# Two spherical convolutions whose first matrices are built in the stage before

### Which function is being tuned?

```python
# attention block, then the experts, then two spherical convolutions
x1 = x  + attention(groupnorm(x))
x2 = x1 + fc2(relu(fc1(groupnorm(x1))))          # one expert for each of 8 channels
x3 = x2 + sphere_conv(groupnorm(x2), w2, b2)
out = x3 + sphere_conv(groupnorm(x3), w3, b3)

def sphere_conv(x, weight, bias):
    # for each output row, 9 taps sampled bilinearly at (x_coords, y_coords) that depend on the row only
    cols = bilinear_sample(x, x_coords, y_coords)
    return einsum(weight, cols) + bias
```

### What was edited?

The tiles from which matrices are made move into an object that lives from the experts to the end; buffers of rows, pairs and outputs are laid over tiles that the earlier stages share. Units are counted through both convolutions (0 to 35). The last expert builds the first convolution's units 0 and 1, and the first convolution builds the second one's units 0 and 1 behind its own unit 17. The rows of units 0 to 2 and the doubled polar rows are asked for by SyncE beside the averages. A tile `rest` pads the new tiles to a multiple of 4096 bytes, so that what is allocated after them keeps its place.

```diff
-def group_stats(nc, mean_i, var_i, avg, ps, n, pin, t, chain, own=None):
+def group_stats(nc, mean_i, var_i, avg, ps, n, pin, t, chain, own=None, meanwhile=None):
...
+        if meanwhile is not None:
+            block.sync(meanwhile)
...
 def experts(...)
...
+                    if last and j < st_.XS:
+                        st_.load_coefs(sp, j, tab)
...
+                    if last and 0 <= s - G0 - 2 < EARLY_GROUPS:
+                        st_.high_group(act, s - G0 - 2)
...
+                    if last and s in (0, 1):
+                        for part in range(3 * s, 3 + 2 * s):
+                            st_.make_wx(dve, 0, part)
+                    if last and 0 <= s - G0 - 1 < EARLY_GROUPS:
+                        st_.build_group(dve, s - G0 - 1)
+                    if last and 0 <= s - G0 - 3 < EARLY_GROUPS:
+                        st_.low_group(dve, s - G0 - 3)
+                    if last and HT - 5 <= s:
+                        st_.make_wx(dve, 1, s - HT + 5)
...
+                    if last and 0 <= s - G0 < EARLY_GROUPS:
+                        st_.spread_group(pool, s - G0)
...
     with nc.Block() as block:
+        block.sync(st_.first_rows(0, x2, xd))
...
+class SphereTiles:
...
+        self.xw = shared.pt[:, 0:self.XS * B * W].rearrange("p (s b w) -> p s b w", s=self.XS, b=B)
+        self.y = shared.ts[0:MAXROWS * C]
...
+    def first_rows(self, conv, xin, xd):
+
+        def meanwhile(sp):
+            self.load_rows(sp, conv, 0, xin)
+            self.load_rows(sp, conv, 1, xin)
+            for b in range(B):
+                for half, r0 in enumerate((0, H - ROWS)):
+                    for k in range(2):
+                        sp.dma_start(xd[b, half * ROWS:(half + 1) * ROWS, :, k * W:(k + 1) * W],
+                                     xin[b, :, r0:r0 + ROWS, :].rearrange("c r w -> r c w")).then_inc(self.doubled, 16)
+            self.load_rows(sp, conv, 2, xin)
+        return meanwhile
...
 def sphere_conv(...)
...
+    last_built = NU + 2 if conv == 0 else NU
...
+            for k in range(2, last_built):
+                if k <= NU:
+                    low_pairs(k - 1)
+                for q in st_.of_unit(base + k):
+                    st_.spread_group(pool, q)
...
-            build(0)
             low_rows(0)
-            low_columns(0)
...
-            build(1)
             low_rows(1)
-            low_columns(1)
             low_rows(2)
...
-                if k + 2 < NU:
+                if k + 2 < last_built:
                     build(k + 2)
...
-                if k + 2 < NU:
+                if k + 2 < last_built:
                     low_columns(k + 2)
...
     group_stats(..., own[0:PO].rearrange("p b g -> p (b g)"),
+                st_.first_rows(conv + 1, xout, xd))
```

More of the change, by code:

```diff
@@ L1198, in project_mix, with experts @@
                 pm[:, 0, 0], B * GROUPS, P, t_out, g.chain, own)
-def experts(nc, ctx, x1, fc1, fc2, b2, x2, t_in, eye, t_out, shared):
+def experts(nc, ctx, x1, fc1, fc2, b2, x2, t_in, eye, t_out, shared, st_, xd, tab):
     g = Scope(nc, ctx, "ml")
+    EARLY_GROUPS = st_.groups_by[2]
+    G0 = 2
     BF = B * FH
@@ L1432, in _, with expert @@
             nc.gpsimd.memset(avg[:, :], 1.0 / P).then_inc(avg_set, 1)
-            with pool.Fori(0, C) as e:
+            def expert(e, last):
                 for s in range(HT):
@@ L1441, in _ @@
                         nc.gpsimd.tensor_tensor(xr[:, q], xr[:, q], b2t[:, :], ALU.add).then_inc(resid, 1)
+                    if last and 0 <= s - G0 < EARLY_GROUPS:
+                        st_.spread_group(pool, s - G0)
+            with pool.Fori(0, C - 1) as e:
+                expert(e, False)
+            expert(C - 1, True)
     aggr = g.sem("aggr")
     with nc.Block() as block:
+        block.sync(st_.first_rows(0, x2, xd))
         @block.vector
@@ L1456, in experts, with __init__, make_wx, load_coefs @@
     group_stats(nc, mv[:, :, 0], mv[:, :, 1], avg[:, :], ps_h[:, 0], B * GROUPS, P, t_out, g.chain)
-def sphere_conv(nc, ctx, name, xin, xd, wl, bt, own, xout, t_in, tab, t_out):
+class SphereTiles:
+    def __init__(self, nc, g, taps, shared):
+        self.nc, self.taps, self.MR, self.KY, self.GR, self.GS, self.CS, self.XS = nc, taps, MAXROWS, 3, 4, 4, 4, 3
+        self.wx = g.sb("wx", [P, 2, 4, MAXROWS, C, 3])
+        self.tmp = g.sb("tmp", [P, self.GS, self.GR, MAXROWS, C, 3])
+        self.M = g.sb("m", [P, self.GS, self.GR, MAXROWS * C])
+        self.Mp = [g.sb(f"m_{k}", [P, 2, MAXCOLS, MAXROWS * C], F32R) for k in ("high", "low")]
+        self.coef = g.sb("coef", [P, self.CS, MAXCOLS, MAXROWS, 3])
+        tiles = 2 * 4 * MAXROWS * C * 3 + self.GS * self.GR * MAXROWS * C * 4 + 4 * MAXCOLS * MAXROWS * C + self.CS * MAXCOLS * MAXROWS * 3
+        self.rest = g.sb("rest", [P, -tiles % (2 * W)])
+        self.xw = shared.pt[:, 0:self.XS * B * W].rearrange("p (s b w) -> p s b w", s=self.XS, b=B)
+        self.xq = shared.pt[:, self.XS * B * W:2 * self.XS * B * W].rearrange("p (s b w) -> p s b w", s=self.XS, b=B)
+        self.qf = shared.tq
+        self.qp = [a[:, 0:self.XS] for a in shared.qk]
+        self.y = shared.ts[0:MAXROWS * C]
+        self.wx_set, self.spread, self.built, self.high_set, self.low_set = (g.sem(k) for k in ("wx_set", "spread", "built", "high_set", "low_set"))
+        self.coef_in, self.x_in, self.doubled = g.sems("coef_in", self.CS), g.sems("x_in", self.XS), g.sem("doubled")
+        self.columns = [len(u[3]) + (u[4] is not None) for u in SPHERE_UNITS] * 2
+        self.first_col = np.cumsum([0] + self.columns[:NU]).tolist()
+        self.groups = [(k, s, min(self.GR, self.columns[k] - s)) for k in range(2 * NU) for s in range(0, self.columns[k], self.GR)]
+        self.spread_by = np.cumsum([0] + [q[2] for q in self.groups]).tolist()
+        self.groups_by = [sum(q[0] < k for q in self.groups) for k in range(2 * NU + 1)]
+    def make_wx(self, dve, conv, part):
+        wl = self.taps[:, conv]
+        if part < 3:
+            src = wl[:, :, part:self.KY * 3:3].rearrange("p (h o) y -> p h o y", h=1).broadcast_to([P, self.MR, C, self.KY])
+            self.nc.vector.tensor_copy(self.wx[:, conv, part], src).then_inc(self.wx_set, 1)
+        else:
+            k = part - 3
+            rows = slice(k * P // 2, (k + 1) * P // 2)
+            src = wl[rows, :, 2 * k:self.KY * 3:3].rearrange("p (h o) y -> p h o y", h=1).broadcast_to([P // 2, self.MR, C, self.KY])
+            self.nc.vector.tensor_copy(self.wx[rows, conv, 3], src).then_inc(self.wx_set, 1)
+    def load_coefs(self, sp, K, tab):
+        n, k = self.columns[K], K % NU
+        if K >= self.CS:
+            sp.wait_ge(self.spread, self.spread_by[self.groups_by[K - self.CS + 1]])
+        src = tab["sphere"][:, self.first_col[k]:self.first_col[k + 1]].rearrange("r s h y -> r (s h y)")
+        sp.dma_start(self.coef[:, K % self.CS, 0:n].rearrange("p s h y -> p (s h y)"),
+                     src.unsqueeze(1).broadcast_to([ROWS, C, n * self.MR * self.KY])).then_inc(self.coef_in[K % self.CS], 16)
+    def load_rows(self, sp, conv, k, xin):
+        r0 = SPHERE_UNITS[k][2]
+        for b in range(B):
+            sp.dma_start(self.xw[:, k % self.XS, b], xin[b, :, r0:r0 + ROWS, :].rearrange("c r w -> r c w")).then_inc(self.x_in[k % self.XS], 16)
+    def first_rows(self, conv, xin, xd):
+        def meanwhile(sp):
+            self.load_rows(sp, conv, 0, xin)
+            self.load_rows(sp, conv, 1, xin)
+            for b in range(B):
+                for half, r0 in enumerate((0, H - ROWS)):
[4 more added lines that the diff above has]
+        return meanwhile
+    def spread_group(self, pool, q):
+        K, s0, n = self.groups[q]
+        shifts, extra = SPHERE_UNITS[K % NU][3:5]
+        variants = [kx for kx, _ in shifts] + ([extra[3]] if extra else [])
+        if s0 == 0:
+            pool.wait_ge(self.coef_in[K % self.CS], (K // self.CS + 1) * 16)
+            pool.wait_ge(self.wx_set, 5 * (K // NU + 1))
+        if q >= self.GS:
+            pool.wait_ge(self.built, q - self.GS + 1)
+        for j in range(n):
+            cf = self.coef[:, K % self.CS, s0 + j].rearrange("p h (o y) -> p h o y", o=1).broadcast_to([P, self.MR, C, self.KY])
+            self.nc.gpsimd.tensor_tensor(self.tmp[:, q % self.GS, j], cf, self.wx[:, K // NU, variants[s0 + j]], ALU.mult).then_inc(self.spread, 1)
+    def build_group(self, dve, q):
+        n = self.groups[q][2]
+        dve.wait_ge(self.spread, self.spread_by[q + 1])
+        if q >= self.GS:
+            dve.wait_ge(self.high_set, q - self.GS + 1)
+            dve.wait_ge(self.low_set, q - self.GS + 1)
+        whole = self.M[:, q % self.GS, 0:n].rearrange("p s m -> p (s m)")
+        self.nc.vector.tensor_reduce(whole, self.tmp[:, q % self.GS, 0:n].rearrange("p s h o y -> p (s h o) y"), AX_X, ALU.add).then_inc(self.built, 1)
+    def high_group(self, act, q):
+        K, s0, n = self.groups[q]
+        act.wait_ge(self.built, q + 1)
```

(81 more changed lines are left out.)

### What did one profiled run look like?

How to read it: one execution, slowest core, us unless ns; L and a number is a source line. 1 busy time by engine, 2 the same in 40 slices (tenths; PEclk the granted TensorE clock), 3 DMA queues, 4 the chain that set the end, 5 groups by cost and what they waited for, 6 DMA issues and landing times. The chain is left out here.

```text
span 2354.2 us, 36055 instructions
## 1 busy us (share of the span) xinstructions
PE 2117.8 (90%) x13392; PEld 1445.2 (61%) x13392; DVE 1388.0 (59%) x2090; ACT 989.0 (42%) x1817; POOL 1047.1 (44%) x698
## 2 busy tenths in 40 slices
PE   4999799999779999989799899999999948994998
PEld 3889544443754444434587787777877836663676
DVE  5444567774456777534344444444444469986995
ACT  2320155555005555533454453444544435523551
POOL 3430557662054776233133232232322338954894
PEclk9999799999879999999799999999999979997999
DMA  9567301110740000326334324424243158826772
GB/s 326 215 235 245 130 28 42 42 41 19 258 140 19 28 28 28 131 98 235 105 109 143 132 90 148 148 90 148 90 148 132 52 162 212 225 82 176 216 220 66
DMA packets 132946, 305.01 MB, mean 130 GB/s; under 512 B 16720, under 2 KB 28368, under 8 KB 124464
## 3 DMA queue, kind: packets, MB, share of 16 engines
q1 hardware_dynamic: 114608, 269.26, 35.0%
q10 hardware_dynamic: 18176, 33.56, 4.1%
HBM read 222.38 MB, written 67.80 MB: 123 GB/s over the span
## 5 line engine op out<-in xcount | busy, mean ns | idle before, releaser
L1004 DVE TENSOR_REDUCE at_nm<-at_ps_a 128x1 f32<-128x512 f32 x494 | 314.5, 679 | 160.9 <-PE at_ps_a L842 155.0
L1387 DVE TENSOR_TENSOR ml_f_low<-sh_pt,ml_f_high 128x512 fp32r<-128x512 f32 x128 | 177.1, 1384 | 390.2 <-ACT ml_f_high L1362 390.2
L1436 POOL TENSOR_TENSOR ml_ht_low<-ml_hf,ml_ht_high 128x512 fp32r<-128x512 f32 x128 | 166.2, 1298 | 536.5 <-ACT ml_hf L1359 536.5
L942 ACT ACTIVATE sh_pt<-at_ps_c 128x512 f32<-128x512 f32 x512 | 278.0, 595 | 230.4 <-PE at_ps_c L859 230.4
L1358 ACT ACTIVATE ml_ht_high<-ml_ps_h,sh_tq 128x512 fp32r<-128x512 f32 x128 | 88.2, 689 | 378.6 <-PE ml_ps_h L1297 318.1
L1308 PE MATMUL ml_ps_o<-ml_f_high,ml_ht_high 128*128 128x512 f32 x512 | 201.3, 393 | 20.8 <-DVE ml_f_low L1387 11.6
L1297 PE MATMUL ml_ps_h<-sh_qk_high,ml_f_high 128*128 128x512 f32 x512 | 205.6, 402 | 10.3 <-issue 6.9
L1297 PE MATMUL ml_ps_h<-sh_qk_low,ml_f_high 128*128 128x512 f32 x512 | 202.0, 394 | 0.0
L1297 PE MATMUL ml_ps_h<-sh_qk_high,ml_f_low 128*128 128x512 f32 x512 | 201.9, 394 | 0.0
L1308 PE MATMUL ml_ps_o<-ml_f_low,ml_ht_high 128*128 128x512 f32 x512 | 200.0, 391 | 0.0
L1308 PE MATMUL ml_ps_o<-ml_f_high,ml_ht_low 128*128 128x512 f32 x512 | 199.8, 390 | 0.0
(11 more groups left out here) (245 smaller groups left out, 5131.6 us busy)
## 6 DMA issues: line engine op xcount, KB each, us to landing
sh_pt<-in_L_conv_fc_weight SPq DMA_DIRECT2D x64, 1024.0 KB, 4.9
sh_pt<-z_scratch SPq DMA_DIRECT2D x104, 384.0 KB, 3.8
sh_ts<-at_q SPq DMA_DIRECT2D x60, 256.0 KB, 2.4
z_scratch<-pj_z SPq DMA_DIRECT2D x32, 384.0 KB, 2.9
sa_xw<-x SPq DMA_DIRECT2D x36, 256.0 KB, 4.7
sb_xw<-x SPq DMA_DIRECT2D x36, 256.0 KB, 4.8
at_q<-in_x SPq DMA_DIRECT2D x32, 256.0 KB, 3.3
x<-pm_y ACTq DMA_DIRECT2D x32, 256.0 KB, 2.9
```

Source lines behind the costliest of these rows:

```text
L942: nc.scalar.activation(pt[:, t, h], ps_c[:, e % RING], ACT.Exp).then_inc(emptied, 1)
L1004: nc.vector.tensor_reduce(nm[:, g % 2, t, h:h + 1], score_bank(e)[1], AX_X, ALU.max, negate=True).then_inc(maxed, 1)
L1387: nc.vector.tensor_tensor(f2p[1][:, s % 2], f2[:, s // CH % 2, s % CH], f2p[0][:, s % 2].bitcast(F32), ALU.subtract).then_inc(f2_low, 1)
L1436: nc.gpsimd.tensor_tensor(hT[1][:, s % 2], hf[:, s % 2], hT[0][:, s % 2].bitcast(F32), ALU.subtract).then_inc(h_low, 1)
```

### How long did it take before?

| What | Value |
| --- | --- |
| time, median of 3 (lowest to highest) | 2365.83 us (2356.12 to 2366.67) |
| the profiled execution's own time | 2356.27 us |
| its span | 2354.2 us |
| PE, DVE, ACT, POOL busy over the span | 2117.8, 1388.0, 989.0, 1047.1 us |
| 1800 to 1880 us (experts): PE, DVE, ACT, POOL busy of 80 us | 78.50, 37.08, 32.22, 25.04 us |
| 1900 to 1910 us (averages before sa): PE busy of 10 us | 1.28 us |
| 2000 to 2050 us (within sa): PE, DVE, POOL busy of 50 us | 48.74, 49.46, 44.89 us |
| 2140 to 2150 us (start of sb): PE busy of 10 us, granted clock, DMA share | 1.12 us, 0.50, 0.99 |

### Faster or slower?

New time over old: 0.9965, so close to no change.

The changed kernel took 2351.52 us (median of 14 runs, 2346.07 to 2357.65), the kernel before beside it 2359.53 us (14 runs). The ratio is 0.9965, with a 95% interval of 0.9955 to 0.9975: faster by about 8 us, clear of the noise, where 25 us were forecast. The profiled execution has a span of 2346.8 us, 7.4 us less than before.

The account below looks back on a forecast made before the run. TensorE was taken to starve in the convolutions, waiting for the matrices' low halves (27.4 and 19.2 us). 5 + 13 + 5 + 10 - 1 - 5 = 27 us, shrunk to 25, gave 2341 us, range 2323 to 2356 us.

Parts of the forecast that it names:

- First products: Start of each convolution: units 0 and 1 ready, so of each first wait of about 9 us some 5 go.
- The price set on the rows: First product of each convolution: gated by normalising and the rows' low halves, five VectorE operations of 0.74 us behind the set-up.
- Later waits: Unit 2 onward: spread some 7 us earlier, VectorE two units less; about 13 us in first convolution, 10 in second.
- the way to the other side: Convolutions: VectorE is the limit, waits of 46.6 us only move, added work gives 2372 us; slower by over 0.5%: 0.04.
- Work moved to other stages: Added work: 1 us in the last expert, about 5 us for second convolution's unit 1 built ahead of its averages.

### Why the prediction had the direction right and the size wrong

A gain of 25 us was forecast, and the ratio of 0.9965 is about 8 us. The main cause of the gain that did not come: VectorE's subtractions can last more than three times as long while GpSimd works beside them (1.94 and 6.27 us below), and this sets the pace of both convolutions. So starting their matrices earlier moved much of TensorE's waiting instead of removing it. With GpSimd's products of coefficients and spread weights made light and VectorE's work left as it was, the ratio to the kernel before went from 0.9965 to 0.9866. The second cause is that issuing the early requests held up the averages, 11.9 us.

The sum went term by term as follows, counted from the last expert's first sum to the last sum of the second convolution, where the traces show 9.7 us gained. The set-up of a convolution is its first operation on VectorE, a unit is 12 or 13 of its output rows, and the low matrices are the low halves of a unit's matrices.

**First products, forecast 5 us each: 8.0 and 7.9 us.** That the first product would no longer wait for its matrices but for the low halves of its rows was right, and so was the size: TensorE's wait there fell from 8.75 and 8.06 us to 3.41 us in both. Counted from the set-up the first product now comes at 4.72 us in the first convolution and at 4.73 us in the second; before, at 12.68 and 12.61 us. The 2.6 us more are five copies of the spread weights, which stood at the start of each convolution on VectorE and now run in the last expert; the prediction did not count them. The price set on the rows came out by luck: it took five subtractions at 0.74 us, the mean of the whole stage over long and short ones. A unit has six, and with GpSimd idle all six take 1.94 us, behind 2.74 us of set-up and normalising.

**Later waits, forecast 13 and 10 us: 3.9 and 4.6 us.** This is the step that failed, and the largest miss, 14.5 us. The prediction took the waits of unit 2 and later as the echo of a late start: with the polar rows asked early and two units less to build, most of them would go. The start did come earlier. GpSimd began to spread the coefficients of unit 2 at 12.8 and 13.5 us behind the set-up, where it began at 27.0 and 26.1 us. But behind the first product TensorE's waits for low matrices only fell from 18.6 and 11.1 us to 13.6 and 6.4 us. What is left of them is the pace of VectorE while GpSimd works beside it. In the changed kernel the six row subtractions of a unit take 1.94 us while GpSimd rests and 6.27 us while it works:

```profile
2143.80 1.94 DVE L1731 SCALAR_TENSOR_TENSOR sb_xn_low<-sh_pt,sb_scale,sb_xn_high 128x512 fp32r<-128x512 f32 x6 [1.98 <-ACT sb_xn_high L1800]
...
2159.92 6.27 DVE L1731 SCALAR_TENSOR_TENSOR sb_xn_low<-sh_pt,sb_scale,sb_xn_high 128x512 fp32r<-128x512 f32 x6
```

These two rows are VectorE's timeline at the start of the second convolution. With GpSimd's products cut from 13 rows to 1 in most units, and everything on VectorE left in place, the two convolutions lost 8.1 and 9.9 us and the ratio went to 0.9866. With GpSimd's order turned, so that it rested more beside reductions and worked beside subtractions, VectorE was busy 33 us longer in its two-input operations and the kernel was slower than before the change, 1.0073. The prediction had named VectorE's limit as the way to the other side, but as a limit of its own work that leaves all waits in place; it is a limit that GpSimd makes, and some of the waits went.

The Trainium skill's page "SBUF — State Buffer", section "Who interferes with whom", states that a VectorE instruction with two SBUF inputs contends with a GpSimd instruction that reads SBUF, under an exclusive lock, and that a tensor_reduce never does on trn2. The traces agree: the subtractions went from 737 to 397 ns in the mean in the second convolution with GpSimd light, and the reductions took 1262 and 1264 ns.

**Not in the sum: what holds the averages, 11.9 us.** The prediction had the rows asked for beside the averages and set no price on it, without a reason. They are 14 requests. SyncE needs 9.16 us behind the experts and 8.91 us behind the first convolution to issue them, and the block of the program that holds them ends for all engines only when SyncE is through. VectorE stood 7.91 us instead of 0.53 us in front of the first averages, and 5.53 us instead of 1.02 us between the second averages and the set-up behind them. With 8 requests on SyncE and 4 on ScalarE in the block, and 2 behind it, the gaps between the stages fell by 5.7 and 3.5 us. At the end this brought 3.9 us, not 9, since unit 2 then waited for polar rows that were not earlier by as much; so this cause stands second. The requests were still worth their price: asked at the start of each convolution as before, with the matrices early all the same, they left the kernel at 1.0007 of the one before.

**Work moved to other stages, forecast 1 and 5 us: 0 and 2.8 us.** The last expert took in two units of the first convolution without ending later. Unit 1 of the second convolution, built ahead of the averages, cost 3.0 us on VectorE: 2.15 us for its two reductions and 0.88 us for its two subtractions, where 1.27 and 0.89 us apiece were counted. The subtractions were short because GpSimd is idle there; the reductions were not shorter than elsewhere, as 1.27 us is the mean of the whole stage and one of the two is half as wide. The copy of the high half, also counted, ran on ScalarE beside them.

The terms as measured: 8.0 + 7.9 + 3.9 + 4.6 - 11.9 - 2.8 = 9.7 us.

**The addresses.** The change pads its tiles so that later ones keep their place. No effect of them is seen in the last 66 products, which took 15.29 us before and after.

### What carries over to other kernels?

Requests put beside a short stage are free only while their issuing is shorter than that stage; count them, at 0.65 us each on SyncE here, against the barrier that ends it, and split them over the issuing engines or over two stages. Before taking a stage's waits for the echo of a late start, take the same instruction's time with GpSimd idle and with GpSimd at work: if it differs threefold, as here, suspect that the two together pace the stage and that starting earlier mostly moves the waits. The order of GpSimd's work is then a tuning knob: let it work beside VectorE's reductions and rest beside its subtractions. Only the turn for the worse was measured here.

### What did the runs show of the hardware?

The six row subtractions of one unit took 1.94 us alone and up to 7.00 us beside GpSimd in the changed kernel, while a reduction of 128 x 1248 elements to 128 x 416 took 1.44 us in the mean in every kernel. Small subtractions are held up too. One of only 3 elements for each partition lasted 2.35 us in the changed kernel, until the instruction of GpSimd that had begun 0.36 us ahead of it was done (timelines of VectorE and GpSimd, 2187.0 to 2188.9 us). With GpSimd light, those of this size took 0.21 us in the mean:

```profile
2186.87 2.35 DVE L1731 SCALAR_TENSOR_TENSOR sb_xn_low<-sh_pt,sb_scale,sb_xn_high 128x3 fp32r<-128x3 f32 x1
2186.51 2.69 POOL L1705 TENSOR_TENSOR sh_qk_low<-sh_tq,sh_qk_high 128x1024 fp32r<-128x1024 f32 x1
```

The turned order of two pieces of GpSimd's work, with no more work on any engine, cost 0.73% against the kernel before where the changed one gained 0.35%.
